# Two steps of attention scores in a row: regrouping TensorE's products by pair, with the other engines' order to match

## Chip, cores and metric

One core of a Trainium2 chip (trn2). The time is the device time of one launch in microseconds; the kernel is written by hand, engine by engine, with semaphores between the engines, and every engine carries out its own list of instructions strictly in order.

## What is computed

The block applies a modulated layer norm to x (4 batches of 512 rows of 128), runs a four-layer Transformer-XL style encoder over it, adds it back with a gate, and then does the same with a mixture of experts (8 experts, top 2). The change touches the encoder only. Cut to that:

```python
for i in range(L):                                   # L = 4 layers, b = 4 batches
    q, k, val = split(h @ W_qkv[i])                  # 16 heads of 64, s = 512
    kr = r @ W_r[i]                                  # keys of positions
    prob = softmax(((q + u) @ k.T + (q + v) @ kr.T) * DH ** -0.5)
    vec = prob @ val
    h = layer_norm(h + vec @ W_o[i], ln1_g[i], ln1_b[i])
    ff = relu(h @ W_ff1[i] + b_ff1[i]) @ W_ff2[i] + b_ff2[i]
    h = layer_norm(ff, ln2_g[i], ln2_b[i])
```

## The kernel before

The encoder is one loop over 16 **items** (layer and batch; the batches of a layer are independent). An item has 8 **pairs** of heads, and a pair has 4 **steps** of 128 query rows, so 32 steps, written out in Python: step n belongs to pair p = n // 4, quarter q = n % 4. The loop is software-pipelined: an item's last attention results, its two layer norms and its feed-forward part are worked off inside the steps of the next item.

Each engine does for step n:

- **TensorE**, `scores(n)`: four products for each of two heads into the PSUM buffer `SB[n % 2]` (two banks): KH·QH, KH·QL, KL·QH (keys and queries split into a high and a low part) and a rank-one term CRP·ONE. The two heads use the two halves of the array's rows (64*128 in the trace) side by side. It waits for the exponentials of step n−2 (`exp_ok`), since they read the same buffer, and at q = 0 for the split keys and queries of the pair (`k_ok`, `ql_ok`).
- **VectorE**: `least(n)` (row minimum, L918), `reciprocals(n-1)` (L923), `turn(n-2)` (a 32x32 block transpose of the scaled probabilities into `TR`, L934).
- **ScalarE**: two exponentials (L706) with the row sums; at q = 2 it also scales the step's probabilities (L718). **GpSimd** scales them in the other three steps (`probs`, L518).
- **SyncE**: `move(p-1)` (L376), 16 DMAs that finish the transposition of a pair from `TR` to `PT`, issued when the pair's fourth `turn` is done; then the position terms (L318) and position keys (L315) for later pairs, and weights in the last item of a layer.
- **TensorE**, `values(p-2)` (L1262): probabilities times values, in two halves at q = 2 and q = 3 (array split by columns, 128*64). The first half waits for `mv_in`, the 16 transfers. `take_vec` (ScalarE, L683) copies the result, `output` (L1270) multiplies by W_o.

The remaining TensorE products are called **fills**: keys `k`, queries `q`, values `v` of the next pair (L1194, L1198), `h1` (transposes of the normed rows), `f1` 0 to 3 and `f2` 0 and 1 (feed-forward, L1220, L1212) and `h` (transposes of the next item's input). The table `FILLS_AT` says at which step each stands. All fills share the two PSUM banks `PJ[0]` and `PJ[1]` in strict turn: `places` numbers them, and `part` makes TensorE wait (`bank_in`) until the fill before last has been taken out of its bank. ScalarE takes all of them (`take_fill`) but `f2`, which VectorE takes in `finish`, pieces 4 and 7 (L909).

The keys are put together by ScalarE (copy from the bank to `KS`), GpSimd `sum_k` (add the position keys, L498), `high_k` (L502), `low_k` (L506); the queries' low part is GpSimd's `low_q` (L511). Each of the two layer norms is spread over the steps: `FINISH` gives the steps of VectorE's pieces (0 residual add, 1 and 5 statistics, 2 and 6 aggregates, 3 and 8 the bias NB), `RSTD_AT` those of GpSimd's power (L491), `NORM_AT` those of ScalarE's normalisation (L691, four instructions), `AFFINE` those of GpSimd's gain and bias (L528, L531). `h1` waits for the second affine piece (`h1_ok`).

## Time and profile before

| | before |
|---|---|
| median of 3 runs | 2078.21 us (2077.49 to 2079.49) |
| profiled execution, its own time | 2076.35 us |
| span of that profile | 2074.5 us |
| mean granted clock of TensorE over the span | 0.972 |
| busy: TensorE / VectorE / ScalarE / GpSimd | 92% / 72% / 70% / 64% |

The loop over the items takes the stretch from about 67 to 1820 us; before it stand the position keys of all layers, after it the mixture of experts. The profile's page lists busy time and groups of instructions; the trace behind it gives every instruction with its start. "PE" is TensorE, "PEld" its weight loads, "DVE" VectorE, "ACT" ScalarE, "POOL" GpSimd, "SPq" the issuing of DMAs by SyncE.

### The profile page before, as it was taken

Reading aid. Unit: us, or ns where it says so; the run is one execution under the profiler, and the core shown is the slowest. Engines: PE = TensorE matmul, PEld = TensorE weight load, DVE = VectorE, ACT = ScalarE, POOL = GpSimd, SP = SyncE. Lnnn points to the kernel's source line nnn. Section 1 sums busy time; section 2 is a strip of 40 time slices with the busy share of each in tenths; the row PEclk is TensorE's granted clock in tenths of the full one; section 3 lists DMA queues with packets and bytes.
Section 4 is the critical chain, followed back from the end, with each engine's and each line's share of the span. In section 5 each row is a group of like instructions: output and inputs, shape, how many; then the busy total and the mean of one; then the engine's idle time right before and its main releaser. Section 6 shows DMA issues by size and latency. Waiting matters only on the chain. (4 is left out here: it accounts for less than half of the span.)

```text
span 2074.5 us, 41239 instructions
## 1 busy us (share of the span) xinstructions
PE 1905.4 (92%) x10484; PEld 1034.3 (50%) x10484; DVE 1496.0 (72%) x2434; ACT 1453.1 (70%) x3455; POOL 1318.8 (64%) x1517
## 2 busy tenths in 40 slices
PE   7799999999999999999999999999999999957395
PEld 2455454545455445454554555454555555525394
DVE  6677777777778687867777777777777877746475
ACT  4577778777777777777777777877777777723185
POOL 1567677676767675757676767666675767563453
PEclk9899999999999999999999999999999999978698
DMA  8477867687868676777777776878687767760243
GB/s 323 116 186 180 197 166 186 165 202 172 197 166 202 167 190 162 194 192 182 176 186 194 171 186 167 203 170 196 160 207 167 188 165 195 185 185 2 78 127 92
DMA packets 174706, 360.03 MB, mean 174 GB/s; under 512 B 41031, under 2 KB 82222, under 8 KB 173408
## 3 DMA queue, kind: packets, MB, share of 16 engines
q1 hardware_dynamic: 172064, 358.39, 69.6%
q14 instruction: 132, 1.08, 0.2%
q0 software_dynamic: 2496, 0.33, 0.1%
q8 instruction: 14, 0.23, 0.0%
HBM read 70.50 MB, written 18.19 MB: 43 GB/s over the span
## 5 line engine op out<-in xcount | busy, mean ns | idle before, releaser
L706 ACT ACTIVATE PR<-SB,MIN 128x512 f32<-128x512 f32 x1024 | 696.2, 687 | 370.2 <-DVE MIN L918 363.4
L918 DVE TENSOR_REDUCE MIN<-SB 128x2 f32<-128x1024 f32 x512 | 626.3, 1223 | 378.1 <-PE SB L1249 371.6
L518 POOL TENSOR_SCALAR PR<-PR,RC 128x512 f32<-128x512 f32 x770 | 526.1, 698 | 533.8 <-DVE RC L923 533.6
L934 DVE STREAM_TRANSPOSE TR<-PR 128x1024 f32<-128x1024 f32 x514 | 630.5, 1227 | 25.4 <-POOL PR L518 19.8
L1262 PE MATMUL PVB<-PT,VV 128*64 128x512 f32 x2080 | 506.5, 608 | 14.4 <-DMA PT<-TR 14.3
L1249 PE MATMUL SB<-KH,QH 64*128 64x512 f32 x1024 | 256.0, 496 | 36.7 <-ACT PR L706 33.6
L1194 PE MATMUL PJ<-HTC,WQKV 128*128 128x512 f32 x516 | 257.1, 620 | 13.1 <-DVE F L939 12.3
L1249 PEld LDWEIGHTS SB<-KH,QH 64*128 64x128 f32 x1024 | 95.5, 183 | 346.9 <-issue 209.8
L1262 PEld LDWEIGHTS PVB<-PT,VV 128*64 128x64 f32 x2080 | 128.6, 136 | 260.0 <-issue 259.9
L706 ACT ACTIVATION_READ_ACCUMULATOR PR<-SB,MIN 128x1 f32 x1024 | 205.8, 201 | 0.0
L1249 PE MATMUL SB<-KH,QL 64*128 64x512 f32 x1024 | 203.3, 393 | 0.0
L1249 PE MATMUL SB<-CRP,ONE 64*128 64x512 f32 x1024 | 202.6, 391 | 0.0
L1249 PE MATMUL SB<-KL,QH 64*128 64x512 f32 x1024 | 202.2, 391 | 0.0
L498 POOL TENSOR_TENSOR KK<-KK 128x512 f32<-128x512 f32 x129 | 165.0, 1279 | 13.0 <-ACT KK L650 13.0
L511 POOL TENSOR_TENSOR QL<-KK,QH 128x512 fp32r<-128x512 f32 x129 | 165.3, 1282 | 11.7 <-ACT KK L656 11.7
L718 ACT ACTIVATE PR<-PR,RC 128x512 f32<-128x512 f32 x256 | 169.6, 714 | 0.0
L506 POOL TENSOR_TENSOR KL<-KK,KH 128x512 fp32r<-128x512 f32 x129 | 165.4, 1282 | 0.1
L1198 PE MATMUL PJ<-WQKV,HTC 128*128 128x128 f32 x1032 | 150.2, 289 | 0.0
L1198 PEld LDWEIGHTS PJ<-WQKV,HTC 128*128 128x128 f32 x1032 | 125.8, 192 | 47.4 <-issue 47.4
L1194 PEld LDWEIGHTS PJ<-HTC,WQKV 128*128 128x128 f32 x516 | 87.5, 189 | 122.1 <-issue 107.9
L1270 PE MATMUL OAC<-WP,VEC 128*128 128x128 f32 x1048 | 138.6, 275 | 4.4 <-ACT VEC L683 4.4
L1270 PEld LDWEIGHTS OAC<-WP,VEC 128*128 128x128 f32 x1048 | 127.5, 192 | 6.9 <-issue 6.9
(188 smaller groups left out, 2206.3 us busy)
## 6 DMA issues: line engine op xcount, KB each, us to landing
PT<-TR SPq DMA_DIRECT2D x2064, 128.0 KB, 2.4
KK<-keys_of_positions SPq DMA_DIRECT2D x131, 256.0 KB, 2.7
keys_of_positions<-PT SPq DMA_DIRECT2D x8, 1024.0 KB, 5.2
WQKV<-in SPq DMA_DIRECT2D x40, 192.0 KB, 3.6
PT<-in SPq DMA_DIRECT2D x23, 322.0 KB, 2.9
Y<-H SPq DMA_DIRECT2D x16, 256.0 KB, 2.8
WP<-in SPq DMA_DIRECT2D x15, 256.0 KB, 4.3
F<-expert_rows SPq DMA_DIRECT2D x23, 132.0 KB, 2.7
```

What stands on the lines that cost most here:

```text
L506: nc.gpsimd.tensor_tensor(KL[:, p % 2, :], KS[:, :], KH[:, p % 2, :].bitcast(F32), ALU.subtract).then_inc(k_ok, 1)
L511: nc.gpsimd.tensor_tensor(QL[:, p % 2, :], QF[:, :], QH[:, p % 2, :].bitcast(F32), ALU.subtract).then_inc(ql_ok, 1)
L518: last = nc.gpsimd.tensor_scalar(pr, pr, RC[:, n % 4, h:h + 1], 1.0, ALU.mult, ALU.mult)
L706: nc.scalar.activation(PR[:, n % 4, h, :], SB[n % 2][:, h * 512:h * 512 + 512], ACT.Exp, bias=MIN[:, n % 4, h:h + 1], scale=-1.0, accum_ou ...
L718: ins = nc.scalar.mul(pr, pr, RC[:, (n - 1) % 4, h:h + 1])
L918: v.tensor_reduce(MIN[:, n % 4, :], SB[n % 2][:, :].rearrange("p (h s) -> p h s", h=2), AX_X, ALU.min).then_inc(min_ok, 1)
L934: v.transpose(TR[:, p % 2, :, :, q, :].rearrange("p j a r -> p a j r"), PR[:, n % 4, :, :].rearrange("p h (k j r) -> p (h k) j r", k=KT, r ...
L1194: ins = mm(bank[:, :], WQKV[:, c:c + P], HTC[:, :], start=True, stop=True)
L1198: ins = mm(bank[:, q * P:(q + 1) * P], HTC[:, q * P:(q + 1) * P], WQKV[:, c:c + P], start=True, stop=True)
L1249: ins = mm(SB[n % 2][:, h * 512:h * 512 + 512], w, part_k[r, p % 2, :], start=(part_q is QH and part_k is KH), stop=(part_q is ONE))
L1262: ins = mm(PVB[r, :], VV[:, p % 4, a, r], PT[:, p % 2, :, h, a, :], start=(a == 0), stop=(a == KT - 1))
L1270: ins = mm(OAC[:, q * P:(q + 1) * P], VEC[:, p % 2, q * P:(q + 1) * P], WO[:, p % PAIRS, :], start=(p == 0 and q == 0), stop=(p % PAIRS == ...
```

## The change

Nothing is computed otherwise; the order on four engines is another.

- **TensorE.** Between the scores of step 4p and 4p+1 now stand `q`, `output` and `v`; between 4p+2 and 4p+3 stand both halves of `values(p-2)` and `k`. The scores of 4p+1 and 4p+2 follow each other directly, and so do those of 4p+3 and 4p+4. Keys are made for pair p+2 (before: p+1). The feed-forward fills move: `h1` from step 17 to 18, ahead of the values there (table `AHEAD`); `f1` 0 and 1 to step 18 behind them; `f1` 2 and 3 to step 22 ahead, `f2` 0 to step 22 behind the values; `h` to step 24; `f2` 1 ahead of the values of step 26.
- **VectorE.** Minima in twos; then at steps 4p: reciprocal and two transposes, then the next reciprocal; at 4p+2: reciprocal, transpose, reciprocal, transpose. The transposes of a pair are complete one step earlier in the list. The pieces of the layer norms stand at even steps, and piece 4, which takes `f2` 0, moves from step 23 to 24.
- **ScalarE.** The scaling of step 4p+2 stands directly behind its exponentials, then `take_vec`, then the fills.
- **GpSimd.** `probs`, then both parts of the keys at q = 0, the queries at q = 1, the sum of the keys after next at q = 3. The first affine pair moves from step 15 to 16.
- SyncE's list is the same.

The diff, cut to its core:

```diff
+    AHEAD = [[] for n in range(STEPS)]
     FILLS_AT = [[] for n in range(STEPS)]
     for p in range(PAIRS):
-        FILLS_AT[p * KT] += [("k", p + 1), ("q", p + 1)]
-        FILLS_AT[p * KT + 1] += [("v", p + 1)]
-    for n, key in ((17, ("h1", 0)), (18, ("f1", 0)), (19, ("f1", 1)), (21, ("f1", 2)), (22, ("f1", 3)), (23, ("f2", 0)),
-                   (25, ("h", 0)), (26, ("f2", 1))):
+        FILLS_AT[p * KT] += [("q", p + 1), ("v", p + 1)]
+    for n, key in ((18, ("h1", 0)), (22, ("f1", 2)), (22, ("f1", 3)), (26, ("f2", 1))):
+        AHEAD[n] += [key]
+    for n, key in ((18, ("f1", 0)), (18, ("f1", 1)), (22, ("f2", 0)), (24, ("h", 0))):
         FILLS_AT[n] += [key]
-    step_of = {key: n for n in range(STEPS) for key in FILLS_AT[n]}
-    FINISH = {0: 10, 1: 11, 2: 12, 3: 13, 4: 23, 7: 26, 5: 27, 6: 28, 8: 29}
-    AFFINE = {0: 15, 1: 15, 2: 31, 3: 31}
+    for p in range(PAIRS):
+        FILLS_AT[p * KT + 2] += [("k", p + 2)]
+
+    FINISH = {0: 10, 1: 12, 2: 12, 3: 14, 4: 24, 7: 26, 5: 28, 6: 28, 8: 30}
+    AFFINE = {0: 16, 1: 16, 2: 31, 3: 31}
     RSTD_AT, NORM_AT = {13: 0, 29: 1}, {14: 0, 30: 1}
-    FIRST, FIRST_ON = places([("kr", i) for i in range(L * PAIRS)] + [("c", 0), ("k", 0), ("q", 0), ("v", 0)], 0)
-    BODY, BODY_ON = places([key for keys in FILLS_AT for key in keys], len(FIRST) % 2)
+    FIRST, FIRST_ON = places([("kr", i) for i in range(L * PAIRS)] + [("c", 0), ("k", 0), ("q", 0), ("v", 0), ("k", 1)], 0)
+    BODY, BODY_ON = places([key for n in range(STEPS) for key in AHEAD[n] + FILLS_AT[n]], len(FIRST) % 2)
...
@@ -553,15 +557,15 @@
                     p, q = divmod(n, KT)
                     if n in RSTD_AT:
                         rstd(it * 2 + 2 + RSTD_AT[n], KT)
-                    if q == 1:
-                        sum_k(p + 1, pairs, loads, BODY, on_bank)
-                        high_k(p + 1, pairs)
-                    if q == 2:
-                        low_k(p + 1, pairs)
-                    if q == 3:
-                        low_q(p + 1, BODY, on_bank)
                     if not on_act_probs(n - 1):
                         probs(n - 1, steps)
+                    if q == 0:
+                        high_k(p + 1, pairs)
+                        low_k(p + 1, pairs)
+                    if q == 1:
+                        low_q(p + 1, BODY, on_bank)
+                    if q == 3:
+                        sum_k(p + 2, pairs, loads, BODY, on_bank)
                     for i in AFFINE:
                         if AFFINE[i] == n:
                             affine(i, it, slot, params)
...
                 for n in range(STEPS):
                     p, q = divmod(n, KT)
-                    if q == 0:
-                        take_vec(p - 3, pairs)
-                        take_fill(("k", p + 1), BODY, fills, pairs)
                     act.wait_ge(min_ok, steps + (n + 1))
                     for h in range(2):
                         nc.scalar.activation(PR[:, n % 4, h, :], SB[n % 2][:, h * 512:h * 512 + 512], ACT.Exp,
                                              bias=MIN[:, n % 4, h:h + 1], scale=-1.0, accum_out=SUM[:, n % 4, h:h + 1]
                                              ).then_inc(exp_ok, 1)
+                    for key in AHEAD[n]:
+                        if on_act(key):
+                            take_fill(key, BODY, fills, pairs)
+                    if on_act_probs(n):
+                        act.wait_ge(rec_ok, steps + (n + 2))
+                        for h in range(2):
+                            pr = PR[:, n % 4, h, :]
+                            ins = nc.scalar.mul(pr, pr, RC[:, n % 4, h:h + 1])
+                        ins.then_inc(act_ok, 1)
+                    if q == 2:
+                        take_vec(p - 2, pairs)
                     for key in FILLS_AT[n]:
-                        if key[0] not in ("k", "f2"):
+                        if on_act(key):
                             take_fill(key, BODY, fills, pairs)
                     if n in NORM_AT:
                         normalise(NORM_AT[n], it)
-                    if on_act_probs(n - 1):
-                        act.wait_ge(rec_ok, steps + (n + 1))
-                        for h in range(2):
-                            pr = PR[:, (n - 1) % 4, h, :]
-                            ins = nc.scalar.mul(pr, pr, RC[:, (n - 1) % 4, h:h + 1])
-                        ins.then_inc(act_ok, 1)
-            for p in range(PAIRS, PAIRS + 3):
-                take_vec(p - 3, (ITEMS - 1) * PAIRS)
+            for p in range(PAIRS, PAIRS + 2):
+                take_vec(p - 2, (ITEMS - 1) * PAIRS)
...
                 for n in range(STEPS):
                     least(n, steps)
-                    reciprocals(n - 1, steps)
-                    turn(n - 2, scales, acts, moves)
+                    if n % KT == 0:
+                        reciprocals(n - 1, steps)
+                        turn(n - 2, scales, acts, moves)
+                        turn(n - 1, scales, acts, moves)
+                        reciprocals(n, steps)
+                    if n % KT == 2:
+                        reciprocals(n - 1, steps)
+                        turn(n - 2, scales, acts, moves)
+                        reciprocals(n, steps)
+                        turn(n - 1, scales, acts, moves)
                     for i in FINISH:
                         if FINISH[i] == n:
                             finish(i, it, slot, link, BODY, fills)
...
                 for n in range(STEPS):
                     p, q = divmod(n, KT)
                     scores(n, steps, loads, pairs)
-                    if q >= 2:
-                        values(p - 2, q - 2, pairs, moves)
-                    for key in FILLS_AT[n]:
+                    for key in AHEAD[n]:
                         if key == ("h1", 0):
                             pe.wait_ge(ld_o, params)
                             pe.wait_ge(h1_ok, it + 1)
+                        part(key, BODY, fills, on_bank)
+                    if q == 2:
+                        for half in range(2):
+                            values(p - 2, half, pairs, moves)
+                    for key in FILLS_AT[n]:
                         if key == ("f1", 0):
                             _, j, c = BODY["h1", 0]
                             pe.wait_ge(bank_in[j], on_bank[j] + c)
@@ -1300,10 +1320,8 @@
                         if key == ("k", PAIRS):
                             _, j, c = BODY["h", 0]
                             pe.wait_ge(bank_in[j], on_bank[j] + c)
-                            pe.wait_ge(ld_w[0], next_layers)
-                        elif key[0] == "k":
-                            pe.wait_ge(ld_w[key[1]], layers)
-                        part(key, BODY, fills, on_bank)
+                        if key[0] == "k":
+                            pe.wait_ge(ld_w[key[1] % PAIRS], next_layers if key[1] >= PAIRS else layers)
                         if key[0] == "v":
                             if p == 3:
                                 pe.wait_ge(ld_wo[0], layers + 16)
@@ -1311,6 +1329,7 @@
                             if p == 3 + PAIRS // 2:
                                 pe.wait_ge(ld_wo[1], layers + 16)
                             output(p - 3, pairs)
+                        part(key, BODY, fills, on_bank)
```

Three places show how the lists change. The names in the rows are tiles: SB holds scores, PJ the fills' banks, PVB the values' result, PT the turned probabilities, YT the transposed normed rows, Z the feed-forward result, RC and SUM the reciprocals and row sums.

TensorE where the first layer norm's rows are transposed, in step 17 before:

```order
L1180 MATMUL PJ<-ident,Y 128x128 [waits bank1_in,h1_ok]
L1180 MATMUL PJ<-ident,Y 128x128 x3
L1244 REGISTER_ALU
L1249 MATMUL SB<-KH,QH 128x512 [waits exp_ok]
L1249 MATMUL SB<-KH,QH 128x512
L1249 MATMUL SB<-KH,QL 128x512 x2
L1249 MATMUL SB<-KL,QH 128x512 x2
L1249 MATMUL SB<-CRP,ONE 128x512 x2
L25 REGISTER_ALU
L1262 MATMUL PVB<-PT,VV 64x512 [waits mv0_in,vec_in]
L1262 MATMUL PVB<-PT,VV 64x512 x3
```

and in step 18 after:

```order
L1266 MATMUL SB<-CRP,ONE 128x512 x2
L1308 ISA
L1309 REGISTER_ALU [waits ld_o]
L1195 MATMUL PJ<-ident,Y 128x128 [waits bank1_in,h1_ok]
L1195 MATMUL PJ<-ident,Y 128x128 x3
L25 REGISTER_ALU
L1279 MATMUL PVB<-PT,VV 64x512 [waits mv0_in,vec_in]
L1279 MATMUL PVB<-PT,VV 64x512 x7
L1317 REGISTER_ALU
L1235 MATMUL PJ<-YT,WP 128x512 [waits bank1_in,bank0_in]
```

`h1` (ident,Y) stood behind the output product and one step's scores ahead of the values; now it stands directly between the scores of step 18 and the whole of `values(2)`, and GpSimd's signal `h1_ok` is waited for there.

VectorE around the taking of `f2` 0, step 23 before:

```order
L918 TENSOR_REDUCE MIN<-SB 128x2 [waits score_ok]
L922 REGISTER_ALU
L923 RECIPROCAL RC<-SUM 128x2 [waits exp_ok]
L25 REGISTER_ALU
L934 STREAM_TRANSPOSE TR<-PR 128x8x4x32 [waits prob_ok]
L908 REGISTER_ALU
L909 TENSOR_TENSOR Z<-PJ,WP 128x256 [waits fill_ok]
L918 TENSOR_REDUCE MIN<-SB 128x2 [waits score_ok]
```

and steps 23 and 24 after:

```order
L925 TENSOR_REDUCE MIN<-SB 128x2 [waits score_ok] x2
L929 REGISTER_ALU
L930 RECIPROCAL RC<-SUM 128x2 [waits exp_ok]
L25 REGISTER_ALU
L941 STREAM_TRANSPOSE TR<-PR 128x8x4x32 [waits act_ok]
L25 REGISTER_ALU
L941 STREAM_TRANSPOSE TR<-PR 128x8x4x32 [waits prob_ok]
L929 REGISTER_ALU
L930 RECIPROCAL RC<-SUM 128x2 [waits exp_ok]
L915 REGISTER_ALU
L916 TENSOR_TENSOR Z<-PJ,WP 128x256 [waits fill_ok]
L925 TENSOR_REDUCE MIN<-SB 128x2 [waits score_ok] x2
```

The add that empties the bank (Z) stood behind the transpose of step 21, in step 23. It now stands behind the transposes of steps 22 and 23 and the reciprocal of step 24.

TensorE after `f2` 0, in step 24 after (the fill `f2` 0 itself stands two fills earlier, in step 22, on the same bank):

```order
L1260 REGISTER_ALU [waits ql_ok,k_ok]
L1261 REGISTER_ALU [waits t0]
L1266 MATMUL SB<-KH,QH 128x512 [waits exp_ok]
L1266 MATMUL SB<-KH,QH 128x512
L1266 MATMUL SB<-KH,QL 128x512 x2
L1266 MATMUL SB<-KL,QH 128x512 x2
L1266 MATMUL SB<-CRP,ONE 128x512 x2
L1209 MATMUL PJ<-HTC,WQKV 128x512 [waits bank1_in]
L1287 MATMUL OAC<-WP,VEC 128x128 [waits vec_in]
L1287 MATMUL OAC<-WP,VEC 128x128 x3
```

The key fill `k` stood first in step 24 before and used the other bank; now the first fill of step 24 is `q`, whose bank (`bank1_in`) is that of `f2` 0.

## Rows read from the trace of the kernel before

**Rows 1.** First part of the page: busy time, share of the span, instructions.

```profile
PE 1905.4 (92%) x10484; PEld 1034.3 (50%) x10484; DVE 1496.0 (72%) x2434; ACT 1453.1 (70%) x3455; POOL 1318.8 (64%) x1517
```

**Rows 2.** Instructions of line L1249: count, ns min/median/max, first and last start.

```profile
L1249 PE MATMUL SB<-KH,QH x1024: 486/496/793, 67.5 to 1816.4; 64*128 64x512 f32 x171
```

**Rows 3.** Timeline, TensorE: start us, duration us, what, idle time before it.

```profile
1001.66 1.06 PE L1270 MATMUL OAC<-WP,VEC 128*128 128x128 f32 x8
1002.55 0.60 PE L1180 MATMUL PJ<-ident,Y 128*128 128x128 f32 x4
1003.08 0.50 PE L1249 MATMUL SB<-KH,QH 64*128 64x512 f32 x2
1003.42 0.40 PE L1249 MATMUL SB<-KH,QL 64*128 64x512 f32 x2
...
1003.88 0.40 PE L1249 MATMUL SB<-CRP,ONE 64*128 64x512 f32 x2
...
1004.21 1.94 PE L1262 MATMUL PVB<-PT,VV 128*64 128x512 f32 x8
...
1006.08 1.13 PE L1220 MATMUL PJ<-YT,WP 128*128 128x512 f32 x2
...
1007.13 0.50 PE L1249 MATMUL SB<-KH,QH 64*128 64x512 f32 x2
```

**Rows 4.** Timeline, all engines, a pair without feed-forward work.

```profile
304.20 1.22 DVE L934 STREAM_TRANSPOSE TR<-PR 128x1024 f32<-128x1024 f32 x1
...
304.76 0.50 PE L1249 MATMUL SB<-KH,QH 64*128 64x512 f32 x2
...
305.56 10.07 SPq L376 DMA_DIRECT2D PT<-TR  x16
...
306.09 1.23 DVE L918 TENSOR_REDUCE MIN<-SB 128x2 f32<-128x1024 f32 x1 [0.67 <-PE SB L1249]
307.23 0.15 DVE L923 RECIPROCAL RC<-SUM 128x2 f32<-128x2 f32 x1
...
307.35 0.69 ACT L706 ACTIVATE PR<-SB,MIN 128x512 f32<-128x512 f32 x1 [1.18 <-DVE MIN L918]
307.56 1.36 POOL L518 TENSOR_SCALAR PR<-PR,RC 128x512 f32<-128x512 f32 x2 [0.21 <-DVE RC L923]
...
308.60 0.20 ACT L706 ACTIVATION_READ_ACCUMULATOR PR<-SB,MIN 128x1 f32 x1
...
318.02 1.94 PE L1262 MATMUL PVB<-PT,VV 128*64 128x512 f32 x8
```

**Rows 5.** DMA issues, last part of the page: KB each, us from issue to landing.

```profile
PT<-TR SPq DMA_DIRECT2D x2064, 128.0 KB, 2.4
```

**Rows 6.** Timeline, the layer norms' pieces on VectorE, ScalarE and GpSimd.

```profile
323.78 0.83 DVE L889 BATCH_NORM_STATS2 ST<-Y 128x6 f32<-128x128 f32 x4
...
327.84 1.02 POOL L491 TENSOR_TENSOR RS<-VE,HALF 128x4 f32<-128x4 f32 x1 [0.23 <-DVE VE L895]
...
330.86 1.36 POOL L518 TENSOR_SCALAR PR<-PR,RC 128x512 f32<-128x512 f32 x2
...
332.40 1.25 DVE L934 STREAM_TRANSPOSE TR<-PR 128x1024 f32<-128x1024 f32 x1 [0.74 <-POOL PR L518]
...
332.96 1.65 ACT L691 ACTIVATE Y<-Y,NB,RS 128x128 f32<-128x128 f32 x4
...
336.00 1.29 POOL L528 TENSOR_TENSOR Y<-Y,WP 128x512 f32<-128x512 f32 x1
```

**Rows 7.** Timeline, VectorE empties the bank of `f2`.

```profile
378.81 0.43 DVE L909 TENSOR_TENSOR Z<-PJ,WP 128x256 f32<-128x256 f32 x1 [1.31 <-PE PJ L1212]
```

**Rows 8.** Timeline of TensorE around the longest pause inside the loop.

```profile
526.07 2.59 PE L1262 MATMUL PVB<-PT,VV 128*64 128x512 f32 x8 [2.45 <-DMA PT<-TR]
...
530.59 1.94 PE L1262 MATMUL PVB<-PT,VV 128*64 128x512 f32 x8
```

**Rows 9.** Windows view, TensorE: stretch, length, busy (instructions), granted clock, DMA, GB/s.

```profile
527.22:530.64 3.42, 3.42 (x14) 0.50 0.94 266
```

More of the change, by code:

```diff
@@ L81, in adaln_block @@
     ITEMS = L * B
-    assert FILLS % 2 == 0 and len(FIRST) % 2 == 0 and PAIRS % 2 == 0
+    assert FILLS % 2 == 0 and PAIRS % 2 == 0
     assert B & (B - 1) == 0 and L & (L - 1) == 0 and FT == 4
@@ L544, in _ @@
             low_q(0, FIRST, [1, 1])
+            sum_k(1, 0, 0, FIRST, [1, 1])
             with pool.Fori(0, ITEMS) as it:
@@ L647, in take_fill @@
                 if kind == "k":
-                    if table is BODY:
+                    if p:
                         wait_alone(act, k_ok, pairs + p)
@@ L876, in _ @@
             dve.wait_ge(zero_ok, 2)
-            for signal, n in ((exp_ok, 4), (mv_in[0], MOVED), (act_ok, 1), (pv_ok, 1), (o_in, 1), (h2_ok, 1)):
+            for signal, n in ((exp_ok, 4), (mv_in[0], MOVED), (act_ok, 1), (pv_ok, 1), (vec_in, 1), (o_in, 1),
+                              (h2_ok, 1)):
                 dve.sem_inc(signal, n)
@@ L1228, in _ @@
                     pe.wait_ge(wc_ok, 1)
+                if key == ("k", 1):
+                    pe.wait_ge(ld_w[1], 16)
                 if key == ("k", 0):
```

## The prediction

> **What bounds the kernel now.** First I read the busy shares: TensorE 92%, the others 64 to 72% [rows 1]. Then the starts of the scores' first product: 512 steps from 67.5 to 1816.4 us [rows 2], 1748.9 / 511 = 3.42 us a step, 109.5 us an item, 16 items. The loop is 1752 of the 2076.35 us of the profiled execution; I sum against that execution, and the median of the runs shown is 1.9 us above it.
>
> Then one step of TensorE [rows 3]. Inside the scores a group follows the one before by 0.23 us ((1003.88 − 1003.42) / 2), but the first takes 0.34 and the step from the last to the next kind of product 0.33. Between plain fills there is no such loss: the eight output products take 0.89 (1001.66 to 1002.55), 0.11 each. Four transposes and the way into the scores take 0.53, which is 0.44 + 0.09. So a passage between scores (64 rows), values (64 columns) and full-width products costs 0.09 to 0.10 before it and as much behind it: **0.19 us a passage**. Values to `f1`, both full precision, pay it too: 1.87 us for four groups of 0.43 (`f1`: 1.05 − 0.19 = 0.86 for two), so it hangs on the shape of the array's use.
>
> An item without waits is then, per pair: scores 4 x 0.92, k and q 0.86 each, v and output 0.89 each, values 3.44, together 10.64, plus 8 passages, 1.52: 12.16. The feed-forward fills add 7.8 (h1 and h 0.44 each, four f1 0.86, two f2 16 x 0.11) and 5 passages, 0.95. Sum 106.1; the item takes 109.5, so 3.4 are waits.
>
> Last, the transfers. The fourth transpose of a pair ends at 305.42, SyncE issues its 16 DMAs for 10.07 us, and the values that need them start at 318.02, 12.6 us after the transpose [rows 4]. The last DMA is issued 9.5 after the first and lands 2.4 later [rows 5]; with the wake-ups that is **12.2 us at least**. In plain pairs the transfers are thus as close to being the bound as TensorE is.
>
> **Part 1, passages saved.** A pair now has 5 passages (scores, block, scores, values, k, scores), the feed-forward part 3 more: 43 an item where there were 69. 26 x 0.19 = 4.9 us; an item without waits would be 101.2. No row shows scores directly behind scores. If they paid a passage all the same, 16 x 0.19 = 3.0 of the 4.9 would be gone; if they paid less than the inner 0.23, nothing visible is gained. I take 0, since the groups inside the scores pay none.
>
> The Trainium skill (TensorEngine Tiling, Tiling Modes, Key Properties) says that changing the tiling mode, not just the tile, drains TensorE. By that rule scores behind scores are free and the 4.9 stand; without it the sum below would be 3.0 an item higher, 48 us.
>
> **Part 2, plain pairs.** Let a round start with the scores of step 4p−1 (time 0). Those of 4p start at 1.0, q, output and v at 2.1, the next scores at 4.9 and 5.9, values at 7.0, k at 10.5, the next round at 11.6 (12.1 now). What the others need, from [rows 4]: scores to minimum 1.33, minimum to exponentials 1.26, these 1.45 (307.35 to 308.80), about 0.1 to the reciprocal, 0.33 to GpSimd, 1.36 there, 0.18 to the transpose (332.22 to 332.40, [rows 6]). The fourth transpose of a pair thus starts at 6.0 and ends at 7.2; VectorE goes through the minimum and the transpose with a pitch of 1.14. The transfers need 12.2, the values and k behind them 4.65, and these lie two rounds later: (7.2 + 12.2 + 4.65) / 2 = **12.0 a round**. GpSimd's list from one probs to the transpose before the next minimum adds up to 11.8. So four plain rounds gain 0.1 each, not 0.5: the saved passages turn into a wait for PT. The keys' move to a half pair ahead costs nothing there: ScalarE copies them by 2.5 of the next round, GpSimd's sum is done by 3.9, and its probs starts at 4.5; a cover of 0.6, and beyond it every microsecond would lengthen GpSimd's 11.8. One key fill more ahead of the loop is some 2 us once at most, and left out.
>
> **Part 3, behind `f2` 0.** The query fill of step 24 has the bank of `f2` 0, and VectorE empties that only behind the transpose of step 23. From the scores of step 23: transpose at 6.0, next instruction 1.15 later, reciprocal, Z for 0.43 [rows 7], signal: the bank is free at 7.8. TensorE has finished both scores at 2.1. **It waits 5.7 us**, with output, v, h and all scores queued behind the query fill. Now the first fill of step 24 has the other bank, and Z runs in step 23. Nothing covers this.
>
> **Part 4, the first layer norm.** `h1` stands ahead of the values and waits for two affine pieces. Time 0 is now the scores of step 11. VectorE's pieces 0, 1 and 2 (the statistics alone 0.83, [rows 6]) put the minimum of 13 at 9.3 (estimate; 7.3 without them). Its exponentials end at 11.9, those of 14 at 13.4. GpSimd: power 9.4 to 10.4, probs of 12, low queries, probs of 13 until 14.4 (1.36 and 1.28 each). Transpose of 13 until 15.8, NB 15.9. ScalarE normalises (1.65) behind its copies from 16.3 to 18.0 and only then makes the exponentials of 15 (to 19.4) and 16 (20.8). So scores 17 start at 19.4 and 18 at 20.8. GpSimd: probs of 15 from 19.8 to 21.2, high and low keys 2.0 more, the affine pieces 1.29 each [rows 6]: **`h1_ok` at 26.0**. Scores 18 end at 21.9, a wait of 4.1. Behind it h1, values, two f1, k (bank free 0.1 late): 7.1. The round that began at 12.0 ends at 33.1, 21.1 us where its work is 13.9.
>
> **Part 5, the second layer norm** goes the same way at steps 28 to 32, without an h1: the first scores of the next item are held by the normalisation (round 0: 14.6 instead of 11.6), and the affine pieces stand ahead of the probs of step 31, so the last transpose comes 4.3 late and the transfers hold the values of round 1 (13.5). Round 5 waits 0.4 for the relu of `f1` 3.
>
> **The sum.** Rounds 0 to 7: 14.6, 13.5, 12.0, 12.0, 21.1, 15.7, 19.7, 11.6 = 120.2 an item, 19.0 of it waits.
>
> **The clock.** After the pause of 2.45 us at 523.6 [rows 8] the granted clock was 0.50, 1.2 GHz, for 3.42 us [rows 9]; values and scores from 526.07 took 4.52 to the next values instead of 1.87 + 1.13 = 3.00, so 1.5 us. The two long waits of an item, 5.7 and 4.1, are followed by work of TensorE's own. I take 1.5 each, 3.0 an item; bounds 0 and 6 (each of four pauses).
>
> The Trainium skill (TensorE: Matmul & The Clock Gate, Why this matters for your kernels) warns that pauses between bursts of products bring the half clock back. By it these 3.0 are due; without it the time is 48 us lower.
>
> 120.2 + 3.0 = 123.2; (123.2 − 109.5) x 16 = 219; 2076.35 + 219 + 1.9 = **2297 us**.
>
> **Rivals.**
>
> *The waits are hidden, faster.* If bank, h1 and normalisation waits together stay under 8.3 us an item (109.5 − 101.2), the change wins; this decides at one place, whether query 7 waits for Z. For it: 0.5 us a pair of TensorE's time is really saved. Against: the wait is in the list and Z is behind a chain of 7.8. With all hidden but the transfers (2.3 an item): 2078 − 6.0 x 16 = 1982.
>
> *Half of it.* One of the two long waits is short, say because VectorE and ScalarE come earlier than I lay them out: 5.5 to 7 us an item less, 2185 to 2209.
>
> *More.* Scores behind scores pay (+48) or each pause brings the half clock (+48): 2345 to 2393.
>
> *The change doesn't do what it says*, so that TensorE's rounds stay as they are: 2078. The built lists show the new order, so this has next to no chance.
>
> **Chances.** Forecast 0.73, half 0.10, more 0.08, hidden 0.07, no change 0.02. Within the forecast's own case the clock (−48 to +48) and an error of 1 us in each long wait (32) leave 2215 to 2345; to hold 8 in 10 I reach into both neighbours: 2190 to 2360. Faster by over 0.2% 0.07, within 0.2% (about what a measurement of this kernel can tell from no change) 0.02, slower 0.91.
>
> **What would show it.** Right: TensorE idle 5 to 6 us ahead of the query product of step 24, ended by VectorE's Z; idle about 4 us ahead of the transposes of Y, ended by GpSimd; plain rounds of 12.0 with values waiting for PT; 0.23 us from the last group of one scores to the first of the next; the granted clock at 0.5 some 32 times. Wrong: plain rounds of 11.6 would refute part 2, an item under 109 parts 3 and 4 together.

## The result: 2294 us, and where the 216 us are in the profile after

| | before | after |
|---|---|---|
| median (4 runs each) | 2078.32 us (2077.49 to 2079.49) | 2294.24 us (2292.64 to 2294.66) |
| ratio to before | | 1.1037, 95% interval 1.1023 to 1.1051 |
| profiled execution, span | 2076.35, 2074.5 | 2292.64, 2290.8 |
| loop, first to last scores' product | 1748.9 | 1967.0 |
| mean granted clock of TensorE | 0.972 | 0.930 |

The prediction was 2297 us. The page of the kernel after begins with the busy times (against [rows 1]); below them the clock in tenths over the 40 slices, and the range of the scores' first product (against [rows 2]):

```profile
PE 1929.0 (84%) x10486; PEld 1110.7 (48%) x10486; DVE 1528.1 (67%) x2434; ACT 1460.7 (64%) x3455; POOL 1317.7 (58%) x1518
...
PEclk9999999999999999989999999999999989988698
```

```profile
L1266 PE MATMUL SB<-KH,QH x1024: 383/493/793, 68.2 to 2035.2; 64*128 64x512 f32 x171
```

TensorE's share fell from 92% to 84%, and its busy time did not fall as 26 saved passages an item would let it: it rose from 1905.4 to 1929.0 us, because part of the work ran at half clock (1894.0 us in the first experiment below, whose loop had 89 us of half clock where this one had 208). The loop, 2035.2 − 68.2 = 1967.0 us, is 218.1 longer than before; all of the loss lies in it.

The waits of TensorE in the whole span, from the view of waits: what it did when the wait ended, what ended it, us in total, times, the longest.

```profile
PE PJ L1209 <- DVE Z L916: 86.8, 16, 5.4
PE PJ L1195 <- POOL Y L534: 61.0, 16, 3.8
PE SB L1266 <- ACT PR L707: 55.9, 46, 1.6
PE PVB L1279 <- DMA PT<-TR: 37.1, 39, 2.2
```

The two large ones stand 16 times, once an item: 5.43 us ahead of the query product for VectorE's Z, 3.81 us ahead of the transposes of Y for GpSimd's affine piece. The third is three waits an item for the exponentials (ahead of scores 1, 2 and 17). All idle time of TensorE in the loop, the transfers' and a few small waits included, comes to 15.2 us an item; before it was 3.2.

To see where they bite I give a table of **rounds**, each the time from the scores of step 4p−1 to those of 4p+3, as in the prediction, mean over the items, from the starts of the scores' first product; behind it what TensorE ran at half clock in the loop, an item.

| round | 0 | 1 | 2 | 3 | 4 | 5 | 6 | 7 | sum | half clock |
|---|---|---|---|---|---|---|---|---|---|---|
| before | 13.5 | 12.7 | 12.6 | 12.3 | 14.7 | 15.1 | 16.6 | 12.1 | 109.6 | 0.4 |
| predicted, without the clock | 14.6 | 13.5 | 12.0 | 12.0 | 21.1 | 15.7 | 19.7 | 11.6 | 120.2 | |
| after | 16.1 | 12.2 | 12.8 | 12.4 | 21.5 | 15.3 | 21.5 | 11.6 | 123.3 | 13.0 |

**The wait behind `f2` 0.** Timeline of the kernel after, all engines, steps 23 and 24 of one item:

```profile
399.08 0.50 PE L1266 MATMUL SB<-KH,QH 64*128 64x512 f32 x2
...
399.89 0.40 PE L1266 MATMUL SB<-CRP,ONE 64*128 64x512 f32 x2
400.13 0.40 PE L1266 MATMUL SB<-KH,QH 64*128 64x512 f32 x2
...
400.43 2.36 DVE L925 TENSOR_REDUCE MIN<-SB 128x2 f32<-128x1024 f32 x2 [3.60 <-PE SB L1266]
...
401.68 0.69 ACT L707 ACTIVATE PR<-SB,MIN 128x512 f32<-128x512 f32 x1 [1.82 <-DVE MIN L925]
...
403.50 1.36 POOL L521 TENSOR_SCALAR PR<-PR,RC 128x512 f32<-128x512 f32 x2 [2.20 <-DVE RC L930]
...
404.96 1.25 DVE L941 STREAM_TRANSPOSE TR<-PR 128x1024 f32<-128x1024 f32 x1 [0.29 <-POOL PR L521]
...
406.18 0.40 DVE L916 TENSOR_TENSOR Z<-PJ,WP 128x256 f32<-128x256 f32 x1
...
406.63 2.07 PE L1209 MATMUL PJ<-HTC,WQKV 128*128 128x512 f32 x2 [5.42 <-DVE Z L916]
```

Read from the scores of step 23 at 399.08, this is the prediction's chain: minimum at 1.35 (1.33 forecast), exponentials at 2.60 (2.59), probs at 4.42, transpose at 5.88 (6.0), Z at 7.10, query product at 7.55 (7.8). The scores of 24 follow the last group of those of 23 by 400.13 − 399.89 = 0.24 us, so scores behind scores pay no passage. The Trainium skill (TensorEngine Tiling, Tiling Modes, Key Properties) has the drain on a change of mode and not of tile; this row agrees.

The query product itself took 2.07 us where its like take 1.13 elsewhere. The windows view shows why (stretch, length, TensorE, weight loads, VectorE, ScalarE, GpSimd, granted clock, DMA share, GB/s); the first row is at the wait of step 18, the second at that of step 24:

```profile
374.97:378.38 3.41, 3.23 (x10) 1.48 (x12) 1.29 (x2) 1.82 (x6) 3.41 (x6) 0.50 0.90 206
405.69:412.52 6.83, 5.89 (x21) 4.86 (x22) 0.89 (x3) 1.63 (x3) 3.75 (x4) 0.50 0.67 154
```

The granted clock was 0.50, 1.2 GHz, through nearly all the work that had waited: query, output, v and h. The second stretch begins 0.94 us ahead of the query product, still in the wait. 208 us of the loop ran so, in 42 stretches (23 of 3.41 us, 19 of 6.83), where I had counted on some 32 of 3.42. They lie at step 24 (5.5 us an item), 18 (5.1) and 2 (2.3).

**The first layer norm**, timeline of the same item, all engines; the scores of step 11 stood at 349.89, those of 15 at 362.43:

```profile
365.78 1.65 ACT L695 ACTIVATE Y<-Y,NB,RS 128x128 f32<-128x128 f32 x4
...
367.34 0.67 ACT L707 ACTIVATE PR<-SB,MIN 128x512 f32<-128x512 f32 x1
...
368.82 0.50 PE L1266 MATMUL SB<-KH,QH 64*128 64x512 f32 x2 [1.34 <-ACT PR L707]
...
369.13 1.36 POOL L521 TENSOR_SCALAR PR<-PR,RC 128x512 f32<-128x512 f32 x2 [1.91 <-DVE RC L930]
...
370.45 0.61 POOL L505 CAST KH<-KK 128x512 fp32r<-128x512 f32 x1
...
371.20 1.27 POOL L509 TENSOR_TENSOR KL<-KK,KH 128x512 fp32r<-128x512 f32 x1 [0.15 <-POOL KH L505]
...
372.43 1.26 POOL L531 TENSOR_TENSOR Y<-Y,WP 128x512 f32<-128x512 f32 x1
...
373.83 1.26 POOL L534 TENSOR_TENSOR Y<-Y,WP 128x512 f32<-128x512 f32 x1
...
375.15 1.12 PE L1195 MATMUL PJ<-ident,Y 128*128 128x128 f32 x4 [3.81 <-POOL Y L534]
...
376.19 4.72 PE L1279 MATMUL PVB<-PT,VV 128*64 128x512 f32 x16
```

From step 11: normalisation at 15.9 (16.3 forecast), scores 17 at 18.9 (19.4), `h1` at 25.3 (26.0), a wait of 3.81 (4.1). GpSimd goes without a pause from the high keys to the second affine piece: its list, not one slow instruction, is the 3.81.

**A plain pair.** Timeline of the same item, VectorE, SyncE and TensorE, from the scores of step 7 (338.14) on; against [rows 4]:

```profile
338.14 0.50 PE L1266 MATMUL SB<-KH,QH 64*128 64x512 f32 x2
...
344.02 1.25 DVE L941 STREAM_TRANSPOSE TR<-PR 128x1024 f32<-128x1024 f32 x1 [0.39 <-POOL PR L521]
...
357.79 3.65 PE L1279 MATMUL PVB<-PT,VV 128*64 128x512 f32 x16 [0.59 <-DMA PT<-TR]
```

The fourth transpose ends 7.13 us into the round (7.2 forecast), the values start 12.52 us after it (12.2 forecast), and the next round 4.64 after that, at 362.43: 24.29 us for two rounds, 12.15 each.

### The profile page after: what moved, and what is told of

Its sections match the earlier page's. It is cut to its first block and busy times, and to the rows that moved or that the text cites. A ratio compares the mean times of both kernels' runs of the same rounds, so it can differ in the third digit from the quotient of the medians.

```text
span 2290.8 us, 41281 instructions
## 1 busy us (share of the span) xinstructions
PE 1929.0 (84%) x10486; PEld 1110.7 (48%) x10486; DVE 1528.1 (67%) x2434; ACT 1460.7 (64%) x3455; POOL 1317.7 (58%) x1518
## 5 line engine op out<-in xcount | busy, mean ns | idle before, releaser
L707 ACT ACTIVATE PR<-SB,MIN 128x512 f32<-128x512 f32 x1024 | 689.0, 684 | 390.4 <-DVE MIN L925 374.3
L925 DVE TENSOR_REDUCE MIN<-SB 128x2 f32<-128x1024 f32 x512 | 600.4, 1213 | 324.3 <-PE SB L1266 323.7
L941 DVE STREAM_TRANSPOSE TR<-PR 128x1024 f32<-128x1024 f32 x514 | 640.1, 1245 | 192.6 <-POOL PR L521 176.4
L1209 PE MATMUL PJ<-HTC,WQKV 128*128 128x512 f32 x518 | 306.6, 675 | 100.0 <-DVE Z L916 86.8
L1279 PEld LDWEIGHTS PVB<-PT,VV 128*64 128x64 f32 x2080 | 155.6, 146 | 333.0 <-issue 331.0
L1266 PE MATMUL SB<-KH,QH 64*128 64x512 f32 x1024 | 236.2, 458 | 58.1 <-ACT PR L707 55.9
L1287 PEld LDWEIGHTS OAC<-WP,VEC 128*128 128x128 f32 x1048 | 149.5, 208 | 79.5 <-issue 79.5
L509 POOL TENSOR_TENSOR KL<-KK,KH 128x512 fp32r<-128x512 f32 x129 | 164.2, 1273 | 19.4 <-POOL KH L505 5.9
L1287 PE MATMUL OAC<-WP,VEC 128*128 128x128 f32 x1048 | 152.0, 292 | 3.7 <-ACT VEC L687 3.7
L930 DVE RECIPROCAL RC<-SUM 128x2 f32<-128x2 f32 x513 | 74.2, 145 | 113.8 <-ACT PR L707 113.8
L659 ACT ACTIVATE QH<-PJ,U 128x512 fp32r<-128x512 f32 x129 | 89.5, 694 | 83.7 <-PE PJ L1209 83.7
```

Of the source, the lines that this page charges most:

```text
L509: nc.gpsimd.tensor_tensor(KL[:, p % 2, :], KS[:, :], KH[:, p % 2, :].bitcast(F32), ALU.subtract).then_inc(k_ok, 1)
L707: nc.scalar.activation(PR[:, n % 4, h, :], SB[n % 2][:, h * 512:h * 512 + 512], ACT.Exp, bias=MIN[:, n % 4, h:h + 1], scale=-1.0, accum_ou ...
L925: v.tensor_reduce(MIN[:, n % 4, :], SB[n % 2][:, :].rearrange("p (h s) -> p h s", h=2), AX_X, ALU.min).then_inc(min_ok, 1)
L941: v.transpose(TR[:, p % 2, :, :, q, :].rearrange("p j a r -> p a j r"), PR[:, n % 4, :, :].rearrange("p h (k j r) -> p (h k) j r", k=KT, r ...
L1209: ins = mm(bank[:, :], WQKV[:, c:c + P], HTC[:, :], start=True, stop=True)
L1266: ins = mm(SB[n % 2][:, h * 512:h * 512 + 512], w, part_k[r, p % 2, :], start=(part_q is QH and part_k is KH), stop=(part_q is ONE))
```

## Experiments

The runs of the kernel before in the three groups had medians of 2079.22 (the first four experiments), 2077.08 (the next four) and 2078.30 us (the last two).

### Z one step earlier: which part is the bank's?

```diff
-    FINISH = {..., 4: 24, ...}
+    FINISH = {..., 4: 23, ...}
```

> The changed kernel with one number undone: piece 4 of the norm (VectorE empties the bank of f2 0) at step 23 again, so it stands behind the minimum of step 23 and ahead of both transposes. Theory (the query product of step 24 waits for that bank): from the scores of 23, minimum at 1.33, next instruction 1.15 later, Z 0.43, signal: bank free at 3.0, TensorE done with both scores at 2.1, so the wait of 5.4 us falls to about 0.9, and the half clock behind it (2 to 3 us an item more) goes too: round 6 from 21.1 to 22.4 us down to 15.0, 16 x 6.7 = 107 us less, 2187 us. If the wait alone counts and the clock costs nothing: 16 x 4.5 = 72 less, 2222 us. Rival (TensorE would then wait elsewhere for the same time, since VectorE or GpSimd sets the pace of the item): no more than 20 us less, above 2270.

Measured: **2203.53 us** (2202.16 to 2204.14), ratio 1.0599 (1.0582 to 1.0617). 91 us less than the change. The table of step 23 makes VectorE take the bank ahead of the minimum of 24. TensorE's waits, view of waits:

```profile
PE PJ L1195 <- POOL Y L534: 60.9, 16, 3.8
...
PE PJ L1195 <- ACT KK L660: 15.2, 16, 1.0
...
PE PJ L1209 <- DVE Z L916: 13.3, 16, 0.8
```

The 5.43 became 0.83, but 0.95 came back behind it: the transposes of the next item's input stand two fills after that query product, and its bank is now emptied late by ScalarE. Round 6 went from 21.5 to 16.0, 5.5 us, and nothing of step 24 ran at half clock any more. The 3.8 ahead of `h1` did not move. So the bank's turn with its clock is 5.5 us of the 13.7 us that the change added to an item.

### `h1` behind the values: is its place the cause?

```diff
-    for n, key in ((18, ("h1", 0)), (22, ("f1", 2)), ...):
+    for n, key in ((22, ("f1", 2)), ...):
         AHEAD[n] += [key]
-    for n, key in ((18, ("f1", 0)), (18, ("f1", 1)), ...):
+    for n, key in ((18, ("h1", 0)), (18, ("f1", 0)), (18, ("f1", 1)), ...):
         FILLS_AT[n] += [key]
```

> The changed kernel with one fill moved: the transposes h1 of step 18 behind the values instead of ahead of them, everything else as changed. Theory: h1_ok comes at the same time, but 3.5 us of values are done while TensorE waits, so of the wait of 3.8 us some 0.3 is left, and f1 0 now waits about 0.9 for ScalarE's copy of the transposed rows: 2.6 us less an item in waits and up to 1.5 in the clock, 42 to 66 us less, 2228 to 2252. Rival (the chain over the first layer norm through probs and exponentials sets the round, TensorE's wait is only its shadow): under 15 us less.

Measured: **2300.31 us** (2299.27 to 2301.67), ratio 1.1065 (1.1046 to 1.1083); no gain, 6 us more. Timeline of the one item, TensorE and ScalarE:

```profile
377.12 0.66 PE L1195 MATMUL PJ<-ident,Y 128*128 128x128 f32 x4 [0.27 <-POOL Y L534]
382.42 3.65 PE L1235 MATMUL PJ<-YT,WP 128*128 128x512 f32 x4 [4.64 <-ACT YT L673]
```

```profile
379.99 1.33 ACT L717 ACTIVATE PR<-PR,RC 128x512 f32<-128x512 f32 x2 [2.22 <-DVE RC L930]
381.23 0.56 ACT L687 COPY VEC<-PVB 128x512 f32<-128x512 f32 x1
381.69 0.58 ACT L673 COPY YT<-PJ 128x512 f32<-128x512 f32 x1
```

The wait ahead of `h1` is gone (0.27), and 4.64 us stand ahead of `f1` 0 instead. In `FILLS_AT` the fill is also taken later by ScalarE: its copy YT stands behind the scaling of step 18, which waits for a reciprocal (L930) that stands, on VectorE, behind a transpose that waits for GpSimd, behind the affine pieces. The edit moved the wait by one fill. What the expectation of a gain left out is ScalarE's list, which the same table sets; a kernel with `h1` behind the values on TensorE and its copy left where it was on ScalarE was not run.

### Both edits

Both diffs together.

> Both edits of the two runs before in one kernel: piece 4 at step 23 and h1 behind the values. Theory: the two waits are independent (rounds 6 and 4), so the savings add: 107 + 55 = 162 less, 2132 us, still slower than the kernel before because of the two layer norms' chains in rounds 4 and 0 (waits of 3 and 4 us an item) and because plain rounds stay at 12 or more. Rival (one hides the other): no more than the larger of the two savings, about 2187.

Measured: **2230.16 us** (2226.45 to 2233.24), ratio 1.0721 (1.0703 to 1.0738): 27 us slower than the first edit alone, and 98 above what was expected. Round 4 is 22.9 us (21.6 with the first edit alone), its wait ahead of `f1` 0 4.6 us, and 10.0 us an item ran at half clock against 5.6. It repeats the second experiment's result on another base: moving `h1` behind the values, and its copy with it, wins nothing.

### Half the transfers

```diff
-    MOVED = 16 * KT * KT
+    MOVED = 16 * KT * KT // 2
...
-                    for j in range(KT):
+                    for j in range(i % 2, KT, 2):
                         sp.dma_start(PT[...
```

> The changed kernel with 8 of the 16 DMAs of each pair's transposition left out (half of the probabilities never reach PT, so that part of the computation is left out; all counts are lowered to match). Theory (values wait for PT in the plain rounds): the transfers need 7.1 instead of 12.2 us, values start when TensorE gets to them, and rounds 1, 2 and 3 fall from 12.0, 12.9 and 12.4 to 11.6 to 11.8, TensorE's own work or GpSimd's list: 2.0 to 2.5 us an item, 32 to 40 less, about 2258 us. Rounds 4 to 7 unchanged within 0.3. Rival (GpSimd's or VectorE's list holds the plain rounds): rounds 1 to 3 unchanged, under 10 us less.

Measured: **2283.74 us** (2283.31 and 2284.17), ratio 1.0984 (1.0962 to 1.1006): 10.5 us less, where 36 were expected. No wait for PT was left; rounds 1 and 2 together fell by 1.8 us, to 11.6 each, TensorE's own time. But round 4 rose by 1.5 us, and the half clock from 13.0 to 16.4 us an item. This kernel leaves out half of the probabilities, as do the two later ones with half the transfers. In this run two things hide the saving, an earlier round that meets the same layer norm and more half clock; a later run separates them.

### Products in the two pauses: what does the clock cost?

```diff
                     scores(n, steps, loads, pairs)
+                    if n in (18, 24):
+                        wait_alone(pe, vec_in, pairs + (p + 1))
+                        for extra in range(3 if n == 18 else 5):
+                            mm(PVB[:, :], WQKV[:, 0:P], HTC[:, :], start=True, stop=True)
```

> The changed kernel with eight products a item more, whose results nobody reads: three 128x512 products into the free values' bank ahead of h1 in step 18 and five at the start of step 24, behind the scores. They take 0.86 us each, 2.6 and 4.3 us, less than the waits of 3.8 and 5.4 us in which they lie, so no wait of another engine ends earlier or later. Theory (the half clock that follows the two long waits costs time of its own): TensorE is idle for no more than 1.3 us at a stretch, the 208 us of half clock in the loop fall below 80, and the kernel gets faster by work added: round 6 from 21.5 to 18.5 to 19.5 and the time by 40 to 70 us, to 2225 to 2255. Rival (the clock costs nothing here, only the waits count): 2294 or a few us more.

Measured: **2227.23 us** (2225.70 to 2227.95), ratio 1.0724 (1.0706 to 1.0742): with *more* work on TensorE 67 us less than the change. Timeline of TensorE at step 24, and the windows view from there to the next scores:

```profile
392.53 4.56 PE L1309 MATMUL PVB<-HTC,WQKV 128*128 128x512 f32 x10
398.02 1.13 PE L1209 MATMUL PJ<-HTC,WQKV 128*128 128x512 f32 x2 [0.93 <-DVE Z L916]
```

```profile
391.50:401.30 9.80, 8.87 (x44) 5.01 (x40) 5.38 (x7) 4.39 (x11) 6.32 (x8) 1.00 0.52 126
```

The query product starts 7.56 us after the scores of step 23 at 390.46, as in the change: the chain of the other engines is untouched. But it takes 1.13 us and not 2.07, the clock is 1.00, and step 24 takes 9.80 us where the change took 12.61 in this item. The half clock fell from 13.0 to 2.1 us an item; what is left is nearly all at step 2, behind the waits for the exponentials. Step 24 went from 11.83 to 9.78 us in the mean of the items, step 18 from 14.23 to 12.14. So the half clock behind the two long waits costs 67 / 16 = 4.2 us an item, shown by a run in which the chains that end the waits stayed as they were.

### Z at 23 and the affine pieces at 15

```diff
-    AFFINE = {0: 16, 1: 16, 2: 31, 3: 31}
+    AFFINE = {0: 15, 1: 15, 2: 31, 3: 31}
```

on top of the first experiment.

> Piece 4 at step 23 (the run at 2203.5) and the first affine pair at step 15 again, so GpSimd does it behind the sum of the keys and ahead of the probs of step 15. Theory (h1 waits for GpSimd, which has probs, both parts of the keys and the affine pieces in a row behind exponentials that the normalisation has delayed): h1_ok comes at 20.8 instead of 26.0 after the scores of step 11, no wait ahead of h1, but f1 0 waits some 2.3 us for the copy of the transposed rows, since the exponentials of 17 and 18 are no earlier. Round 4 from 21.6 to 19.5 or 20, 16 x 1.8 = 29 us less and up to 20 more by the clock: 2155 to 2175. Rival (GpSimd's probs of step 15, now 2.6 us later, hold the exponentials of 17 and 18 back and eat it up): 2195 to 2215.

Measured: **2166.27 us** (2163.47 to 2168.93), ratio 1.0431 (1.0413 to 1.0448), in the expected range. TensorE, at the same place:

```profile
354.55 0.63 PE L1195 MATMUL PJ<-ident,Y 128*128 128x128 f32 x4
355.11 3.65 PE L1279 MATMUL PVB<-PT,VV 128*64 128x512 f32 x16
360.73 1.95 PE L1235 MATMUL PJ<-YT,WP 128*128 128x512 f32 x4 [1.96 <-ACT YT L673]
```

`h1` no longer waits; GpSimd's affine pieces run ahead of the probs of step 15 and the keys, not behind them. Round 4 went from 21.6 to 18.8. What is left there is 1.96 for ScalarE's copy of YT, which stands behind the four exponentials of steps 17 and 18; the scores of 17 had themselves waited for those of 15, behind the normalisation. With both edits the two numbers of the tables account for 128 of the 216 us.

### The bank's turn alone, in the kernel before

```diff
-    FINISH = {..., 4: 23, ...}
+    FINISH = {..., 4: 24, ...}
```

> The kernel before with piece 4 of the norm at step 24 instead of 23: the same number as in the change, in the old order of the lists. There VectorE reaches it behind one minimum and one transpose of step 24, 4.3 us after the scores of 24 begin, and the key product of step 24, on the other bank, still goes ahead of the query product. Theory (what counts is how long VectorE's list is ahead of the add, and what TensorE has beside it): TensorE would come to the query product at 2.1 and waits 2.2 us, 16 x 2.2 = 35 us more, 2114 us, a third of what the same number costs in the changed order. Rival (the add is a small matter on an engine at 72%, and the banks' turn hides it): under 8 us more.

Measured: **2137.44 us** (2134.93 to 2138.42), ratio 1.0292 (1.0275 to 1.0309): 60 us more than before where 35 were expected. The wait was forecast well, timeline of TensorE:

```profile
379.75 1.12 PE L1194 MATMUL PJ<-HTC,WQKV 128*128 128x512 f32 x2 [1.88 <-DVE Z L909]
```

The rest is the clock. Windows view, from the scores of step 24 on:

```profile
375.60:381.23 5.63, 3.75 (x17) 1.64 (x18) 2.75 (x4) 2.95 (x8) 2.68 (x4) 1.00 0.49 128
381.23:384.64 3.41, 3.41 (x18) 2.66 (x15) 1.96 (x3) 1.74 (x5) 0.92 (x2) 0.50 0.00 0
```

A pause of 1.88 us was enough to be followed, 1.5 us later, by a stretch at half clock, in 14 of the 16 items; step 25 took 5.07 us at the median against 3.54. 1.88 × 16 = 30 and 1.5 × 14 = 21 make 51 of the 60; how the other 9 arise was not measured. One number in one table, without any regrouping, costs this much.

### The kernel before with half the transfers

The diff of the fourth experiment, on the kernel before.

> The kernel before with 8 of the 16 DMAs of each pair's transposition left out (half of the probabilities never reach PT). Theory (in the kernel before, the plain pairs are TensorE's own 12.13 us, with the transfers just under it; only the first items of a layer wait for them): plain pairs stay at 12.1, the waits of the values (0.9 us an item on average) go, about 14 to 18 us less, 2060 to 2064. Rival (the plain pairs were held by the transfers all along, and the saved passages had nothing to do with it): pairs fall below 12.0 and the time by over 30 us.

Measured: **2059.76 us** (2058.86 to 2059.97), ratio 0.9915 (0.9899 to 0.9932), as expected. All plain rounds are 12.13 us, none of them at half clock: that is TensorE's own time of a plain pair, 12.16 in the prediction. With the 11.57 of round 7 of the change, the regrouping saves 0.56 us a plain pair on TensorE. Waiting for the transfers costs the kernel before 17 us in all.

### Products in the pauses and half the transfers

The diffs of the fifth and the fourth experiment together, on the change.

> The kernel with the busy products in the two pauses (2227 us), and 8 of the 16 DMAs of each pair's transposition left out, so half of the probabilities never reach PT. It asks why halving the transfers took only 10.5 us off the changed kernel though rounds 1 and 2 fell by 1.8 us together. Theory A (the first layer norm's chain over VectorE, GpSimd and ScalarE runs on its own time, so TensorE arrives earlier and waits there instead): with the clock held up, rounds 1 to 3 again fall by about 1.9 us together, and rounds 3 and 4 give back about 1.2 at steps 14 to 16: 10 to 16 us less, 2211 to 2217. Theory B (round 4 lost only to more half clock, 6.6 us against 5.1 at step 18): the full 28 us less, 2199.

Measured: **2211.01 us** (2209.42 to 2214.51), ratio 1.0644 (1.0626 to 1.0662): 16 us less than with the transfers. Rounds 0 to 2 fell by 0.3, 0.6 and 0.9 us, but round 4 rose by 0.9, from 19.5 to 20.3, at a half clock of 1.7 us an item. With the clock held, half of what the transfers' waits had cost comes back at the layer norm: the early rounds deliver their scores sooner, and `h1` still waits for the chain through VectorE, GpSimd and ScalarE. With the clock held, shorter transfers are thus worth 1.0 us an item, and 10.5 / 16 = 0.7 in the change itself, not the 2.3 that its waits for PT add up to.

### The kernel before with the low queries one step earlier

```diff
-                    if q == 3:
+                    if q == (2 if p % 4 == 3 else 3):
                         low_q(p + 1, BODY, on_bank)
```

> The kernel before, with the low part of the queries done by GpSimd at q = 2 instead of q = 3 in pairs 3 and 7 only, ahead of the probs of step 13 and 29. Theory (of the 3.4 us of waits in an item before, 1.0 and 1.2 stand ahead of the scores of steps 16 and 0, where GpSimd ends the low queries 1.0 us after TensorE is there): both scores start as soon as TensorE is there; the transposes of 13 and 29 come 1.2 us later, which VectorE has free. Step 15 from 4.14 to about 3.1 and step 31 from 4.4 to 3.1; what is won at step 31 may be lost in part to the transfers of the plain pairs. 1.1 to 2.3 us an item, 18 to 37 us less, 2041 to 2060. Rival (the later probs hold the exponentials back by as much): within 5 us of before.

Measured: **2056.31 us** (2054.22 to 2058.50), ratio 0.9894 (0.9877 to 0.9910). **It beats both kernels**, the one before by 1.1%. The timeline of the kernel before at the scores of step 16:

```profile
334.78 1.27 POOL L511 TENSOR_TENSOR QL<-KK,QH 128x512 fp32r<-128x512 f32 x1
...
334.79 0.69 ACT L706 ACTIVATE PR<-SB,MIN 128x512 f32<-128x512 f32 x1 [0.18 <-DVE MIN L918]
...
335.47 0.68 ACT L706 ACTIVATE PR<-SB,MIN 128x512 f32<-128x512 f32 x1
...
336.38 0.50 PE L1249 MATMUL SB<-KH,QH 64*128 64x512 f32 x2 [1.29 <-ACT PR L706]
```

and of this one:

```profile
334.13 1.28 POOL L511 TENSOR_TENSOR QL<-KK,QH 128x512 fp32r<-128x512 f32 x1
...
335.48 0.69 ACT L706 ACTIVATE PR<-SB,MIN 128x512 f32<-128x512 f32 x1 [0.18 <-DVE MIN L918]
335.73 0.19 PEld L1249 LDWEIGHTS SB<-KH,QH 64*128 64x128 f32 x2 [0.83 <-issue]
335.74 0.50 PE L1249 MATMUL SB<-KH,QH 64*128 64x512 f32 x2
```

The profile put the 1.29 us down to the exponentials of ScalarE. But scores 16 need those of step 14, and the pair at 334.79 and 335.47 is that of step 15, whose buffer is the other one; in the second kernel scores 16 start in the middle of it. What the scores waited for was GpSimd's low part of the queries, which ended at 336.05 in the first kernel and at 335.41 in the second. In both, scores 16 start 0.33 us behind that end. Against the start of scores 15 (332.02 and 332.72) that end comes 4.03 and 2.69 us later; step 15 went from 4.04 to 3.00 us in the mean, step 31 from 4.37 to 3.03. The waits for the exponentials are gone from the view of waits. Part of the gain is eaten by the values of step 2, which now wait 0.4 us an item for PT, and by those of step 6, which wait 0.6 where they had waited 0.4.

## Why the prediction came out as it did, step by step

**What bounds it, and part 1 (passages).** Held. Scores behind scores follow at 0.23 to 0.24 us, a plain pair of TensorE takes 11.57 us (11.6), and the same pair before takes 12.13 when nothing is waited for (12.16). The 4.9 us an item rest on the passage's 0.19 and their count (the row that the prediction cites for values to `f1` gives less, 1.87 − 4 × 0.43 = 0.15); 8 × 0.56 = 4.5 of them are measured directly.

**Part 2 (plain pairs).** The mechanism held, the transfers took up the whole gain. The size of the term was off: "7.2 + 12.2 + 4.65" gave 12.0 a round, the one instance above gives 7.13 + 12.52 + 4.64 = 24.29, 12.15 a round, and the mean of rounds 2 and 3 is 12.4 to 12.8. So "four plain rounds gain 0.1 each" missed: these two rounds lost 0.1 each against the 12.3 to 12.6 of before. And the worth of their waits is less than their sum, since `h1` takes half of it back.

**Part 3 (the bank of `f2` 0).** Held: 5.43 us against 5.7, 16 times, ended by Z, and taking it away by one number gave 91 us.

**Part 4 (first layer norm).** The place and the cause held (3.81 against 4.1, GpSimd's second affine piece; moving it one step took the wait away). The round was over-sized: with the clock out of the way it is 19.5 us, not 21.1. `h1` came 25.3 us after scores 11 and not 26.0, and the round began at 12.5 and not 12.0: 1.2 of the 1.6.

**Part 5 (second layer norm).** Held in the main. The exponentials hold scores 1 and 2 of the next item by 1.27 and 1.24 us, so round 0 is longer, as forecast; but it is 15.8 with the clock mostly held, not 14.6, and round 1 is 12.5, not 13.5. The sum of the two, 28.3, is the forecast's 28.1. The half clock at step 2 decides how it divides. In the change, five of the items after the first kept the full clock there: 15.1 and 12.9 us, with 1.2 us of waiting for PT in round 1, much as forecast. In the other ten the half clock made them 16.6 and 11.8, and the transfers, under way meanwhile, were waited for only 0.2 us. Round 5 took 15.3 and not 15.7; no wait for the relu of `f1` 3 is in the trace.

**The clock.** This is the term that was mis-sized: "1.5 each, 3.0 an item" against 4.2 shown for the two long waits alone, and some more at step 2 that was not in the forecast at all. The cause is in the length of the stretches: the price came from the one of 3.42 us in [rows 9], but behind the long waits the half clock often lasted 6.83 us. Step 24, 9.78 us when the pause is filled, took 11.3 us in the six items with 3.41 us of half clock, 1.6 more, and 12.1 in the ten with 6.83, 2.3 more; step 18, 12.14 when filled, took 13.8 in eight items and 14.7 in the other eight. The bounds of 0 and 6 held it.

**The sum.** 120.2 + 3.0 = 123.2 an item was forecast, 123.3 measured, and that is closer than the terms deserve. With the clock held the rounds add up to 119.1: part 4 was 1.6 and round 5 0.4 too high, rounds 2 and 3 together 1.0 too low, and the clock's 1.2 made up the rest. An account that fits: 101.2 of work, 15.2 of idle that the trace shows, 4.2 of clock; of the 2.7 that are left about 1.0 is half clock at step 2 (6.79 us in the mean, 5.76 where the clock stayed up), and part is what each wait costs beyond its idle time (step 0 waits 1.35 us for scores 1 and takes 5.50, 1.65 longer than step 4, 3.85 us). The rest was not measured.

**The rivals.** "The waits are hidden" is excluded by the two waits, "half of it" by their sizes. "More" had two parts: scores behind scores pay nothing, and half clock behind each pause was nearer the truth than its chance of 0.08 said, though at 4.2 it stays below its 6. The forecast's own case, 2215 to 2345, takes the waits' error of 32 only downwards; upwards too it would have ended at 2377. The change does what it says.

**What made 216 us of a regrouping that saves 4.9 us of work an item.** The bank's turn with its clock, 91 us (first experiment). The affine pieces behind the keys, 37 us (sixth). The other 88 us of the sixth kernel lie at the layer norms: rounds 0 and 4 are 2.6 and 4.1 us an item above before, 6.7 × 16 = 107, less what rounds 6 and 7 gain. With scores in twos ScalarE gets four exponentials at a time behind the normalisation, and TensorE's next scores and `f1` wait for the last of them. No run removed that part; it is read from the trace alone.

## What to carry to other kernels

Where engines work through fixed lists, cost a reordering by the signals it delays and not by the work it saves: write down, for each wait, which list position releases it, on all engines, the one that copies a result included; one entry of a table, moved one step earlier in the new order, won 91 us, and moved one step later in the old order cost 60. Give a pause of a few microseconds ahead of TensorE work more than its length: here 67 of 216 us were its half clock, and idle products of no use won them back. And where a wait stands on several semaphores, compare the end of each candidate with the start before believing the name in the trace; that comparison gave the only kernel here that computes everything and beats both.

## What the runs showed that I had not expected

- The half clock came behind pauses as short as 1.88 us, in 14 of 16 items (windows 375.60 to 384.64 above), and behind a wait of 5.4 us it lasted 6.83 us in 10 of 16 items. In the change it also came behind two waits in a row, 1.35 us and 1.0 to 1.4 us, ahead of scores 1 and 2, in 10 of 16 items. The Trainium skill (TensorE: Matmul & The Clock Gate, Why this matters for your kernels) warns of pauses between bursts; these runs agree that such pauses bring the half clock, and it came here behind pauses of 1.88 us, shorter than that advice names.
- Items with half clock at step 2 had a round 0 1.5 us longer and a round 1 1.1 us shorter than those without: with the transfers as the next limit, most of what the clock took came back.
- A step in which TensorE waits takes 0.1 to 0.3 us more than the idle time that the trace shows for it (step 16 1.07 for 0.99, step 0 1.65 for 1.35).
